# TensorE transposes with VectorE copies in place of DMA transposes, exponentials ahead of the step's other ScalarE work, and two wide null-value products a pair

## What was changed

Each 128-token tile of `xnbf` and `o_sb` is transposed by eight TensorE transposes into a `pw` bank (as bf16, under the name `pwb`) and copied out by VectorE one slot later; the stages are `xp`/`xc` and `op`/`oc`. The last block's four output tiles are transposed inside the first feed-forward group, and ScalarE copies those. In ScalarE's loop the exponential goes ahead of the slot's stages. The null values of a pair take two products of 260 columns in place of eight of 65.

```diff
+def put_xp(b, B, slots):
+    for k, l in enumerate(slots):
+        put(b, l, "xp", B, k)
+        put(b, l + 1, "xc", B, k)
+def put_op(b, slots):
+    for k, l in enumerate(slots):
+        put(b, l, "op", 4 * b - 4 + k)
+        put(b, l + 1, "oc", 4 * b - 4 + k)
+put_xp(0, 1, (13, 15, 17, 19))
+put_xp(1, 2, (18, 24, 25, 30))
+put_xp(2, 3, (17, 18, 23, 24))
+put_op(1, (4, 5, 6, 7))
+put_op(2, (5, 6, 11, 12))
+put_op(3, (5, 7, 9, 11))
...
 # TensorE: work_wait, tokens_ready, stage
+        elif last[0] == "xp":
+            pe.wait_ge(s_xc, 4 * last[1] - 3 + last[2])
+        elif last[0] == "op":
+            pe.wait_ge(s_oc, last[1] + 1)
...
-            for k in range(4):
-                pe.wait_ge(s_xnT[k], 16 * b)
+            pe.wait_ge(s_xc, 4 * b)
...
+            elif kind == "xp":
+                B, k = s[1], s[2]
+                work_wait(pe, s)
+                pe.wait_ge(s_xn, 4 * B + k + 1)
+                for c in range(ND):
+                    tr = pe.transpose(pwb[:, WBANK[s], c * 128:(c + 1) * 128], xnbf[:, k, c * 128:(c + 1) * 128],
+                                      ident[:])
+                tr.then_inc(s_xp, 1)
+            elif kind == "op":
...
 # TensorE: values, at the end of a pair
-                for qt in range(4):
-                    for hh in range(2):
-                        mm = pe.matmul(pav[:, hh, qt * 65:qt * 65 + 65], attnT[:, st % 6, hh, 256:384],
-                                       vn[:, qt, :], start=False, stop=True, skip_group_check=True)
+                for hh in range(2):
+                    mm = pe.matmul(pav[:, hh, 0:260], attnT[:, st % 6, hh, 256:384],
+                                   vn[:].rearrange("k t e -> k (t e)"), start=False, stop=True,
+                                   skip_group_check=True)
...
 # TensorE: feed-forward, first product
+                if g == 0 and 8 <= fc < 12:
+                    k = fc - 8
...
+                    for c in range(ND):
+                        tr = pe.transpose(pwb[:, k % 2, c * 128:(c + 1) * 128], o_sb[:, k, c * 128:(c + 1) * 128],
+                                          ident[:])
+                    tr.then_inc(s_op, 1)
...
 # VectorE
+            elif kind == "xc":
+                B, k = s[1], s[2]
+                i = 4 * B + k
+                ve.wait_ge(s_xp, i - 3)
+                ve.tensor_copy(xnT[:, :, i * 128:(i + 1) * 128],
+                               pwb[:, WBANK["xp", B, k], :].rearrange("p (c t) -> p c t", c=ND)).then_inc(s_xc, 1)
+            elif kind == "oc":
+                i = s[1]
+                ve.wait_ge(s_op, i + 1)
+                ve.wait_ge(s_score, FIRST[i // 4 + 1])
+                ve.tensor_copy(QO[:, :, i * 128:(i + 1) * 128],
+                               pwb[:, WBANK["op", i], :].rearrange("p (c t) -> p c t", c=ND)).then_inc(s_oc, 1)
...
 # ScalarE
         for sl in range(NS + LAG):
+            if sl < NS:
+                exps(sl)
             for s in SCHED[sl]:
                 stage(s)
-            if sl < NS:
-                exps(sl)
...
 # SyncE
-                sy.dma_start_transpose(xnT[:, :, i * 128:(i + 1) * 128], xnbf[:, k, :]).then_inc(s_xnT[k], 16)
...
-                        sy.dma_start_transpose(QO[:, :, i * 128:(i + 1) * 128], o_sb[:, k, :]).then_inc(s_oT[k], 16)
```

More of the change, by code:

```diff
@@ L219 @@
 for _s in ORDER:
-    if _s[0] in ("g2", "cm", "ss"):
+    if _s[0] in ("g2", "cm", "ss", "xp", "op"):
         _key = _s
@@ L242 @@
     else:
-        _free[_i] = SLOT[({"cm": "cmc", "g2": "g3", "w": "wadd", "v": "vev"}[_key[0]],) + _key[1:]]
+        _free[_i] = SLOT[({"cm": "cmc", "g2": "g3", "w": "wadd", "v": "vev", "xp": "xc", "op": "oc"}[_key[0]],) + _key[1:]]
 def build_program():
@@ L290, in build_program @@
     psb = pst.enter_context(nc.psum_tensor("psb", [128, 4, 1024], BF16))
+    pad = pst.enter_context(nc.psum_tensor("pad", [128, 2, 512], F32))
+    pwb = pst.enter_context(nc.psum_tensor("pwb", [128, 2, 1024], BF16))
     xnT = sb("xnT", [128, ND, T], BF16)
@@ L308, in build_program @@
     ones_f = cfp[:, 40:168]
+    ident = sb("ident", [128, 128], BF16)
     s8col = sb("s8col", [128, 1], F32)
@@ L350, in build_program @@
     s8r = r2.enter_context(nc.sbuf_tensor("s8r", [128, 64], F32))
-    ident = r2.enter_context(nc.sbuf_tensor("ident", [128, 128], BF16))
     wkv32 = r2.enter_context(nc.sbuf_tensor("wkv32", [128, 2, ND, 64], F32))
@@ L413, in build_program @@
     s_xn = sem("s_xn")
-    s_xnT = [sem(f"s_xnT{k}") for k in range(4)]
+    s_xp = sem("s_xp")
+    s_xc = sem("s_xc")
     s_um = sem("s_um")
@@ L434, in build_program @@
     s_evac = sem("s_evac")
-    s_oT = [sem(f"s_oT{k}") for k in range(4)]
+    s_op = sem("s_op")
+    s_oc = sem("s_oc")
+    s_ocl = sem("s_ocl")
     s_stg = [sem(f"s_stg{k}") for k in range(4)]
@@ L541, in stage @@
                     tr.then_inc(s_xt, 1)
+            elif kind == "xp":
[8 more added lines that the diff above has]
+                i = s[1]
+                work_wait(pe, s)
+                pe.wait_ge(s_evac, NP * (i // 4 + 1))
+                for c in range(ND):
+                    tr = pe.transpose(pwb[:, WBANK[s], c * 128:(c + 1) * 128], o_sb[:, i % 4, c * 128:(c + 1) * 128],
+                                      ident[:])
+                tr.then_inc(s_op, 1)
             elif kind == "kt":
@@ L612, in stage @@
                     pe.wait_ge(s_wout, 64)
-                    pe.wait_ge(s_oT[i % 4], 16 * (i // 4 + 1))
+                    pe.wait_ge(s_oc, i + 1)
                 for c in range(c0, c1):
@@ L696, in tensor @@
                 mm.then_inc(s_mm1, 1)
+                if g == 0 and 8 <= fc < 12:
+                    k = fc - 8
+                    if k == 0:
+                        pe.wait_ge(s_evac, NB * NP)
+                        pe.wait_ge(s_thr, 2)
+                        pe.wait_ge(s_wadd, NW)
+                    if k >= 2:
+                        pe.wait_ge(s_ocl, k - 1)
+                    for c in range(ND):
+                        tr = pe.transpose(pwb[:, k % 2, c * 128:(c + 1) * 128], o_sb[:, k, c * 128:(c + 1) * 128],
+                                          ident[:])
+                    tr.then_inc(s_op, 1)
             for jj in range(4):
@@ L700, in tensor @@
                     n = 2 * i + hh
[L701 to L704, removed]
+                    if n == 2:
+                        pe.wait_ge(s_ocl, 4)
                     if n >= 4:
@@ L707, in tensor @@
                     if n >= NW:
-                        pe.wait_ge(s_oT[jj], 16 * NB)
+                        pe.wait_ge(s_ocl, 4)
                         for c in range(ND):
@@ L766, in job @@
                 ve.wait_ge(s_xt, 8)
-                for k in range(4):
-                    ve.wait_ge(s_xnT[k], 16 * (NB - 1))
+                ve.wait_ge(s_xp, 4 * NB - 4)
             ve.wait_ge(s_wfree, u)
@@ L805, in stage @@
                 elif B > 1:
-                    ve.wait_ge(s_xnT[k], 16 * (B - 1))
+                    ve.wait_ge(s_xp, 4 * B - 7 + k)
                 ve.tensor_scalar(xnbf[:, k, :], xr_sb[:, k, :], mv[:, B, k, 0:1], rstd[:, B, k:k + 1], ALU.subtract,
@@ L887, in evacuate @@
             if p == 0 and b > 0:
-                for k in range(4):
-                    ve.wait_ge(s_oT[k], 16 * b)
+                ve.wait_ge(s_op, 4 * b)
             ve.tensor_tensor(o_sb[:, :, p * 128:(p + 1) * 128].rearrange("q t (h d) -> q h t d", h=2),
@@ L1004, in scalar @@
                 if g == 0 and fc == 24:
-                    for j in range(4):
-                        ac.wait_ge(s_oT[j], 16 * NB)
+                    ac.wait_ge(s_op, 4 * NB)
                 if g > 0 and fc == 0:
@@ L1009, in scalar @@
                 ac.activation(h_sb[:, fc, :], ps[:, k % 4, :], AF.Relu, bias=b1_sb[:, fc:fc + 1]).then_inc(s_h, 1)
+                if g == 0 and 8 <= fc < 12:
+                    i = 4 * NB - 4 + fc - 8
+                    ac.wait_ge(s_op, i + 1)
+                    ac.wait_ge(s_score, NS)
+                    ac.activation(QO[:, :, i * 128:(i + 1) * 128],
+                                  pwb[:, i % 2, :].rearrange("p (c t) -> p c t", c=ND), AF.Copy).then_inc(s_ocl, 1)
     def gpsimd(gp):
```

## The computation

```python
xn = layernorm(x)
# attention on xn
k, v = split(xn @ Wkv)                       # one head of 64 each
q = layernorm(xn) * gamma @ Wq               # 16 heads of 64
k, v = concat(null_k, k), concat(null_v, v)  # two null rows in front
q, k = l2norm(q) * q_scale, l2norm(k) * k_scale
sim = where(causal (the first 64 tokens see each other), 8 * q @ k.T, -inf)
attn_out = concat_heads(softmax(sim) @ v) @ Wout
# feed-forward on xn
ffn_out = relu(xn @ quantize(W1).T + b1) @ quantize(W2).T + b2
y = x + attn_out + ffn_out
```

## Where the time went without the edit

| what | value |
|---|---|
| median of 3 runs | 891.08 us (887.73 to 891.59) |
| the profiled execution: its time, its slowest core's span | 891.65 us, 890.1 us |
| spans of the 8 cores | 879.5 to 890.1 us |
| TensorE (PE) busy | 819.7 us, 92% |
| ScalarE (ACT) busy | 443.1 us, 50% |
| VectorE (DVE) busy | 372.6 us, 42% |
| GpSimd (POOL) busy | 186.0 us, 21% |
| DMA transposes | 12 into `xnT`, 16 into `QO`, median 4.6 us from issue to landing |

### Profiler output for the unedited kernel

One profiled execution on the slowest core, in us unless ns is written; L12 is line 12 of the kernel. 1 busy time (PEld: TensorE's weight loads), 2 busy tenths in 40 slices (PEclk: granted clock), 3 DMA queues, 4 the chain that ended last, 5 costly groups with the idle time before them and its releaser, 6 DMA issues.

```text
span 890.1 us, 17657 instructions; the slowest of 8 cores (879.5 to 890.1 us)
## 1 busy us (share of the span) xinstructions
PE 819.7 (92%) x6208; PEld 408.7 (46%) x6208; DVE 372.6 (42%) x484; ACT 443.1 (50%) x556; POOL 186.0 (21%) x203
## 2 busy tenths in 40 slices
PE   3778888898998899999999999999999999999998
PEld 2444445444544445545444444444444444444443
DVE  5687687886678467567598200000000001000000
ACT  3468789898999789898533002330024300233000
POOL 2565255333336111211100411001110011100100
PEclk9999799998998799999999999999999999999999
DMA  8719899698657988777876321001210012100101
GB/s 264 252 26 233 205 197 301 204 202 235 194 175 172 199 254 239 212 235 221 204 248 204 119 95 48 1 1 48 95 48 1 1 48 95 48 0 1 48 24 48
DMA packets 65443, 121.10 MB, mean 136 GB/s; under 512 B 33616, under 2 KB 34128, under 8 KB 65360
## 3 DMA queue, kind: packets, MB, share of 16 engines
q1 hardware_dynamic: 62256, 112.74, 44.9%
q0 software_dynamic: 2528, 6.88, 3.4%
q10 hardware_dynamic: 576, 0.35, 0.2%
HBM read 100.10 MB, written 14.68 MB: 129 GB/s over the span
## 4 chain that ended last, share of the span: by engine, by line
PE 73%; issue 7%; ACT 7%; DVE 6%; DMA 4%; SPq 2%; POOL 1%; DVEq 0%; ACTq 0%; POOLq 0%
PE ps L694 25%; PE pw L717 12%; PE pav L717 12%; PE ps L641 6%; ACT attnT L980 5%; PE pw L615 5%; PE pav L661 5%; PE pw L588 3%; DMA Wqb<-Wout 2%; DVE bst L793 1%; SPq L1108 1%; DMA xr_sb<-x 1%; PE pw L600 1%; ACT rs L972 1%; PE pw L710 1%
## 5 line engine op out<-in xcount | busy, mean ns | idle before, releaser
L980 ACT ACTIVATE attnT<-ps,negC 128x1024 bf16<-128x1024 f32 (+1 forms) x320 | 305.9, 1011 | 35.6 <-PE ps L641 34.7
L1009 ACT ACTIVATE h_sb<-ps,cfp 128x512 bf16<-128x512 f32 x128 | 87.9, 687 | 301.0 <-PE ps L694 301.0
L694 PE MATMUL ps<-xnT,W1q 128*128 128x512 bf16 x1024 | 221.7, 379 | 0.0
L694 PEld LDWEIGHTS ps<-xnT,W1q 128*128 128x128 fp8e4 x1024 | 100.1, 98 | 120.6
L661 PEld LDWEIGHTS pav<-vones,attnT 128*128 128x128 bf16 x2176 | 103.6, 101 | 79.8 <-issue 38.8
L641 PE MATMUL ps<-QO,khsT 64*128 64x512 bf16 (+3 forms) x640 | 119.5, 367 | 21.5 <-ACT attnT L980 12.9
L1058 POOL TENSOR_TENSOR attnT<-attnT,od_mask 128x256 bf16<-128x256 bf16 x128 | 91.1, 720 | 211.5 <-ACT attnT L980 208.9
L661 PE MATMUL pav<-vones,attnT 128*128 128x65 bf16 x2176 | 119.7, 198 | 13.8 <-DVE o_sb L890 11.4
L911 DVE TENSOR_TENSOR stg<-pav,stg 128x512 f32<-128x512 f32 x16 | 11.0, 691 | 267.7 <-PE pav L717 259.7
L1067 POOL TENSOR_TENSOR stg<-stg,b_sb 128x1024 f32<-128x1024 f32 x16 | 37.4, 2342 | 373.3 <-DMA stg<-ypart 270.0
L717 PE MATMUL pw<-W2q,h_sb 128*128 128x512 fp8e4 x512 | 112.1, 379 | 0.0
(11 more groups left out here) (96 smaller groups left out, 446.2 us busy)
## 6 DMA issues: line engine op xcount, KB each, us to landing
stg<-W1T SPq DMA_DIRECT2D x64, 512.0 KB, 6.3
stg<-W2T SPq DMA_DIRECT2D x64, 512.0 KB, 5.0
y<-stg SPq DMA_DIRECT2D x15, 512.0 KB, 2.9
xw<-x SPq DMA_DIRECT2D x24, 256.0 KB, 6.5
ypart<-xw SPq DMA_DIRECT2D x24, 256.0 KB, 6.1
stg<-ypart SPq DMA_DIRECT2D x12, 512.0 KB, 4.2
xr_sb<-x SPq DMA_DIRECT2D x8, 512.0 KB, 10.9
wq<-Wq SPq DMA_DIRECT2D x8, 512.0 KB, 13.0
```

The costliest lines, as they stand in the source:

```text
L694: mm = pe.matmul(ps[:, k % 4, :], W1q[:, c, fc * 128:(fc + 1) * 128], xnT[:, c, g * BW:(g + 1) * BW], start=(c == 0), stop=(c == ND - 1))
L980: ac.activation(attnT[:, st % 6, :, j0:512], ps[:, 2 * (st % 2):2 * (st % 2) + 2, 0:512 - j0], AF.Exp, bias=negC[:, 0:1]).then_inc(s_exp, 1)
L1009: ac.activation(h_sb[:, fc, :], ps[:, k % 4, :], AF.Relu, bias=b1_sb[:, fc:fc + 1]).then_inc(s_h, 1)
```

## Expected

The prediction took TensorE, busy for 92% of the span, to bound the kernel. Its terms, 5 - 6 + 2 + 3 - 1 - 2 = 1 us, gave 892 us, between 875 and 906, no clear change.

## Measured

The kernel now needs 4.6% more time.

The changed kernel takes 932.36 us (median) against 891.34 us for the kernel before in the same comparison: a ratio of 1.0464, 95% interval 1.0425 to 1.0504, so 41 us slower. The profiled execution has a span of 929.3 us, against 890.1.

A forecast was written before the change was run, and what follows sets the result against it.

The forecast's parts named there:

- The transposes cost TensorE's work, 5 us net after the null products: TensorE: 28 tiles of eight transposes add 12 us, wider null products give back 7 us; net 5 us more.
- The exponential ahead of the stages gives back half of 12.9 us of waits, and costs 2 us for late queries: ScalarE's order: TensorE's waits for exponentials shrink by 6 us; normalized queries one exponential later cost 2 us in the first block.
- VectorE's copies make it late, 3 us, through its evacuations: VectorE: 24 copies of about 0.85 us, 20 us in all, add 3 us to TensorE's 11.4 us of waits for evacuations.
- its tail: Strongest way to slower: adjacent transposes on one bank wait for VectorE's copies behind 2 us jobs; 24 stalls of 0.6 us, 905 us.
- Two wide products save 7 us: TensorE, null products: 0.43 us a pair falls to about 0.22 with two of 260 columns; 32 pairs give back 7 us.
- A steadier clock gives 2 us: Granted clock, averaging 0.91 to 0.94 in attention from 90 to 340 us: steadier after the change, perhaps 2 us gained.
- Removing the DMA transposes gives 1 us: TensorE's waits for DMA transposes: they held it for only 0.6 us, so their removal gives 1 us.

## Afterwards

### Why the prediction was wrong

It gave 892 us, no clear change, with 906 as the upper end; measured were 932. The main cause of the loss is that TensorE, which takes its work in order, stands in front of the two `pw` banks until their former user is done, on top of the work of the transposes themselves: of the 39.2 us between the spans of the two profiled executions 23.8 are more idle time of TensorE and 15.4 more busy time. The changed kernel's trace has 11.9 us of transposes waiting for a logarithm that reads the bank (the first half of the reciprocal square root that normalizes queries), and 18.0 us of transposes (5.1), projections (11.9) and a sum of squares (1.0) waiting for VectorE's copy out of it; the kernel before had neither. For the logarithms the runs show it: with ScalarE's old order put back the kernel took 909.8 us, 22 less, and with the logarithm ahead only in the slots that hold a transpose 924.3, 8 less. For the copies the trace alone says it. ScalarE runs dry behind these waits: its idle time ahead of exponentials rose from 35.6 to 85.2 us.

Point by point:

- **"The transposes cost TensorE's work, 5 us net after the null products."** This is the step that failed first: it priced the work alone and put the waiting for a shared bank at nothing in the sum, where TensorE's idle time rose by 23.8 us. The work was under-sized too: 12 us expected for the transposes and 18.8 measured, 7 us expected back from the null products and 0.5 measured, so 18 net in place of 5. With seven of eight transposes left out the changed kernel still took 934.1 us, but the granted clock fell and the other products took longer, so this does not show the work to be free. Sixteen tiles in slots where query projections use both banks lost 33 us, 2.1 us each; the other twelve nearly nothing.
- **"The exponential ahead of the stages gives back half of 12.9 us of waits, and costs 2 us for late queries."** Wrong sign. Those waits came out at 14.1 us. With DMA transposes kept, the order (with the wide products, which alone changed nothing) took 902.8 us, 11.7 more than before: the logarithm that ends a bank's use now stands behind an exponential, and query projections waited 7.4 to 8.9 us for it on each core, 2.8 to 3.6 before; one DMA transpose was also waited for longer (5.9 us on the slowest core, 0.6 before). With TensorE transposes kept, putting the old order back gave 909.8 us. The two parts alone cost 18.8 and 11.7 us, together 41: they hit the same hand-over, since ten of the 24 tiles transposed in attention wait for the logarithm that frees their bank. Taking that logarithm ahead in those slots alone gave 924.3 us.
- **"VectorE's copies make it late, 3 us, through its evacuations."** The copies were cheaper than expected (0.69 us, not 0.85), and the waits for evacuations fell from 11.4 to 6.9 us. The copies hurt where the prediction had put only its tail: as the release of a bank. That tail (adjacent transposes on one bank, 24 stalls of 0.6 us, 905 us) named half of the mechanism, sized each stall at less than a third of the 2.1 us that a tile cost, and left out the logarithm and the idle ScalarE.
- **"Two wide products save 7 us."** A pair was to cost 0.22 us, taken from the columns of full-width matmuls, and cost 13.2/32 = 0.41, where eight narrow ones cost 0.43. With the wide products alone the kernel ran at 1.001 of the time before.
- **"A steadier clock gives 2 us."** Wrong sign. The mean granted clock of the slowest core went from 0.975 to 0.972, but that core had the lowest clock of the eight before: the medians of the two dies went from 0.984 and 0.981 to 0.973 and 0.972. In the worst stretch it was 0.86, against 0.94 for the same work before.
- **"Removing the DMA transposes gives 1 us."** About right for the wait: they had held TensorE for 0.6 us.

The Trainium skill, page "VectorE: DVE Perf Modes", section "Rules for kernel authors", advises TensorE for a 128 x 128 transpose where a PSUM destination will do. Here the measurement went the other way: even with the better order of ScalarE, the TensorE transposes, in a PSUM destination that they shared, made the kernel 2% slower; no run gave them a bank of their own. The page "Perfetto Trace Analysis", section "Identifying Performance Opportunities", says that a repeated gap on the engine that should be saturated can mean that there is not enough SBUF or PSUM for the next tile. The trace agrees: in the two stretches with those 16 tiles TensorE's idle time rose from 9.7 to 29.3 us.

What stays open is how the 18.8 us that the transposes cost with ScalarE's old order divide into waiting and work. The trace shows 17.5 us of waits for a shared bank (14.7 for copies, 2.8 for logarithms), but no run took those waits away, and TensorE's idle time rose by only 6.2 of the 17.2 us between the spans, as other waits shrank; 11.0 us are more busy time of TensorE. Taking the copies first in their slot changed nothing (911.9 us), and an almost idle first pass on VectorE little (17.2 us between the kernels with and without TensorE transposes). Transposes with a bank of their own, and fewer transposes under the old order, which would separate the two, were not tried.

### What to carry to other kernels

Before moving work onto an engine that runs in order, ask who holds the buffer that it will write, which engine frees it and what that engine does first: the price is the round trip beside the work (23.8 us of idle time and 15.4 of busy time here). A reorder that looks harmless on one engine can be the release that another waits for; follow every stage that it pushes back to the wait that it ends. DMA transposes that finish in the background (4.6 us each, 0.6 us of waiting in all) were cheaper in this kernel than quick ones that take TensorE's time and a shared PSUM bank.

### What the runs showed of the hardware

Eight back-to-back transposes of 128 x 128 in bf16 take TensorE about 0.61 us; a bf16 copy of 128 x 1024 out of PSUM takes VectorE 0.69 us, as long as a float32 copy of 128 x 512 (0.69 us). With 196 of 224 transposes left out the granted clock fell (0.89 to 0.81 from 190 to 270 us, 0.972 to 0.962 over the span), and TensorE's busy time stayed at 834 us for 835. Behind waits the granted clock was at its lower level, 1.2 GHz: it was 0.50 from 194 to 197 us, and eight transposes that elsewhere take 0.61 us took 1.01 us there, after two waits of 1.56 and 0.36 us.
